# A reshaped attention interleaved with the last expert of a mixture, gates by GpSimd's power, and a spectral recurrence with both directions per lane

**Trace summary.** One profiled execution on the slowest core, in us unless ns is written; L12 is line 12 of the kernel. 1 busy time (PEld: TensorE's weight loads), 2 busy tenths in 40 slices (PEclk: granted clock), 3 DMA queues, 4 the chain that ended last, 5 costly groups with the idle time before them and its releaser, 6 DMA issues.

```text
span 675.0 us, 9770 instructions
## 1 busy us (share of the span) xinstructions
PE 593.6 (88%) x3408; PEld 525.4 (78%) x3408; DVE 426.3 (63%) x889; ACT 360.9 (53%) x660; POOL 181.4 (27%) x264
## 2 busy tenths in 40 slices
PE   5797978698779888979999999987669999999997
PEld 4666566467467776868999999974466899999996
DVE  0384662635666665573867766667854787776965
ACT  0172553123367768464777776643415477777661
POOL 3001000110157775100000000010010897867530
PEclk9898997597779998779999999999578999999999
DMA  8980000630306600002633333200000353343000
GB/s 287 340 287 19 1 0 1 231 98 0 101 18 135 181 0 1 2 20 60 178 83 92 101 94 90 83 1 1 0 1 23 81 163 94 75 101 99 5 1 30
DMA packets 38548, 53.64 MB, mean 79 GB/s; under 512 B 4442, under 2 KB 30072, under 8 KB 38364
## 3 DMA queue, kind: packets, MB, share of 16 engines
q1 hardware_dynamic: 36188, 51.45, 26.8%
q10 hardware_dynamic: 2032, 1.63, 0.9%
q0 software_dynamic: 288, 0.05, 0.1%
HBM read 50.49 MB, written 3.68 MB: 80 GB/s over the span
## 4 chain that ended last, share of the span: by engine, by line
PE 65%; DVE 17%; ACT 8%; issue 3%; POOL 2%; DMA 2%; SPq 1%; ACTq 1%; DVEq 0%; POOLq 0%
PE P L769 20%; PE P L814 19%; PE P L2025 2%; PE P L1833 2%; DMA patches<-in_patches 2%; PE P L1902 2%; PE P L1945 2%; PE P L778 2%; DVE yn L318 1%; DVE stats L302 1%; POOL pt_lo L1027 1%; PE P L2055 1%; ACT hid_hi L550 1%; PE P L2184 1%; POOL rstd L330 1%
## 5 line engine op out<-in xcount | busy, mean ns | idle before, releaser
L543 ACT ACTIVATE gelus<-P,b1now 128x334 f32<-128x334 f32 x192 | 100.9, 540 | 72.9 <-PE P L769 70.9
L814 PE MATMUL P<-hid_hi,w_parts 128*128 128x334 f32 x576 | 119.8, 316 | 0.0
L330 POOL TENSOR_TENSOR rstd<-varr,neghalf 128x3 f32<-128x3 f32 (+1 forms) x22 | 17.9, 813 | 374.7 <-DVE varr L308 374.6
L710 DVE TENSOR_TENSOR gelus<-gelus,cwB 128x668 f32<-128x668 f32 x84 | 72.9, 879 | 61.3 <-ACT gelus L543 61.2
L814 PEld LDWEIGHTS P<-hid_hi,w_parts 128*128 128x128 f32 x576 | 94.7, 188 | 1.9 <-issue 1.4
L814 PE MATMUL P<-hid_lo,w_parts 128*128 128x334 f32 x384 | 90.1, 316 | 0.0
L716 DVE TENSOR_TENSOR hid_lo<-gelus,hid_hi 128x668 fp32r<-128x668 f32 x96 | 79.1, 871 | 3.2 <-ACT hid_hi L550 3.1
L550 ACT ACTIVATE hid_hi<-gelus 128x668 fp32r<-128x668 f32 x96 | 68.0, 755 | 11.2 <-DVE gelus L710 11.1
L1027 POOL TENSOR_TENSOR pt_lo<-pt,pt_hi 128x668 fp32r<-128x668 f32 (+1 forms) x36 | 59.3, 1648 | 40.0 <-ACT pt_hi L1186 39.9
L814 PEld LDWEIGHTS P<-hid_lo,w_parts 128*128 128x128 f32 x384 | 65.4, 189 | 0.0
L769 PE MATMUL P<-x_hi,w1a_hi 128*128 128x334 f32 x192 | 63.4, 330 | 1.3 <-ACT gelus L543 1.0
(11 more groups left out here) (322 smaller groups left out, 1128.2 us busy)
## 6 DMA issues: line engine op xcount, KB each, us to landing
raw<-in_w SPq DMA_DIRECT2D x16, 576.0 KB, 5.8
raw<-in_w SPq DMA_DIRECT2D x16, 384.0 KB, 3.7
raw<-in_w SPq DMA_DIRECT2D x32, 192.0 KB, 4.9
cwB<-cw_rows SPq DMA_DIRECT2D x28, 167.0 KB, 3.1
k_group<-k_start SPq DMA_DIRECT2D x3, 1002.0 KB, 7.0
patches<-in_patches SPq DMA_DIRECT2D x2, 1280.0 KB, 11.9
vst<-v_start SPq DMA_DIRECT2D x1, 2304.0 KB, 8.5
wqkv<-in_qkv_w SPq DMA_DIRECT2D x1, 1536.0 KB, 13.8
```

Of the source, the lines that this page charges most:

```text
L330: nc.gpsimd.tensor_tensor(rstd[:, t], varr[:, t], neghalf[:, t], ALU.pow).then_inc(s("ln_rstd"), 1)
L543: nc.scalar.activation(gelus[b][:, c, :], P[:, (6 * b + c) % 4, 0:NP], ACT.Gelu if moe == 0 else ACT.Gelu_apprx_tanh, bias=b1now[par][:, c ...
L710: nc.vector.tensor_tensor(both, both, weight.unsqueeze(1).broadcast_to([128, 2, NP]), ALU.mult).then_inc(s("moe_scaled"), 1)
L814: last = mm(dst, w, x_, start=False, stop=(done and n >= 3 and c == HC - 1))
```

**Timings so far.**

- time, median of 3 runs: 675.17 us
- the profiled execution: 676.79 us, span 675.0 us
- mean granted TensorE clock: 0.916
- TensorE busy: 593.6 us (88%)
- VectorE busy: 426.3 us (63%)
- ScalarE busy: 360.9 us (53%)
- GpSimd busy: 181.4 us (27%)

**Reference program.**

```python
h = h + retention(layernorm(h), ...)                 # scores * decay, then values
h = h + mixture_0(layernorm(h), ...)                 # softmax attention of 12 heads, layernorm, 8 experts
h = h + attention_1(layernorm(h), ...)
h = h + mixture_1(layernorm(h), ...)                 # 8 experts and spectral features

# attention_1: G=2 groups, HG=4 heads, HD=24
q = (x @ Wq).reshape(b, 1, n, G, HD).transpose(0, 3, 1, 2, 4)
kv = (x @ Wkv).reshape(b, n, 2, G, HG, HD).transpose(2, 0, 3, 4, 1, 5)
attn = einsum('bghnd,bghne->bghde', kv[0] * SCALE, kv[1])
attn = softmax(attn, axis=-1)
out = einsum('bghde,bgne->bghnd', attn, q[:, :, 0])
out = out.transpose(0, 2, 1, 3, 4).reshape(b, n, c)   # the reshaped form: token and head mix
return out @ Wproj + bproj

# the mixtures: top 2 of 8, gates that are the softmax of the two best logits
he = gelu(t @ w1[e] + b1[e]); out += cw[:, e] * (he @ w2[e] + b2[e])

# spectral features of mixture_1, two directions of a recurrence over the 333 tokens
a = (-2 + clip(x @ v_w + v_b, -3, 3)) - 1j
d[0] = a[0]; d[i] = a[i] - 1 / d[i-1]                 # and e likewise from the other end
G = 1 / (d + e - a); feats = clip([G.real, G.imag], -10, 10)
return ffn_out + bk_scale * (feats @ out_w + out_b)
```

**Modification.**

- The last expert of the first mixture leaves `moe_tensor` and its order is written out: hidden and outputs of image 0, then image 1's hidden products with image 0's turning and attention among them; image 1's attention lies among the first hidden products of the second mixture.
- The attention's head product takes context and query as plain fp32 (before: high and low parts side by side in a padded, broadcast copy `atS`). It is made of 32x32 pieces, every fourth token at a time, each written where the reshaped layout wants it (`head_pieces`), so that an image's result lies in three banks and goes out in three copies by ScalarE. Before, each of the 16 units of both images went out in four copies, one for each quarter, half of them on ScalarE and half on VectorE.
- Gates of both mixtures are taken from the two best logits; all but the first come from GpSimd's power of e (`gate_power`) and not from ScalarE's exponential. Two small activations load ScalarE's tables in advance.
- The spectral recurrence holds both directions in one lane (42 lanes of 16 steps in place of 72 of 19), the input product makes two sequences in place of four, and sum, inverse and clamp are done in the 42 lanes, with GpSimd's power in place of VectorE's reciprocal.
- At the first mixture's beginning the last attention steps come before the hidden chunks, the low parts of image 0 go to GpSimd, biases and first outputs come earlier. Normalisations write no second copy of the upper 64 channels. The remainders of the query and key weights come after the retention's values.

```diff
+KV_BANKS = (4, 5, 3, 3, 4, 5)
+Q1_BANKS = ((4, 5), (6, 7))
+CTX_BANKS = (2, 0)
+HEAD1_BANKS = ((3, 4, 5), (5, 6, 7))
+OUT1_BANKS = (2, 6, 7, 5, 6, 7)
...
-        def reshuffled(u, quarter):
-            b, first = u // 8, (u % 8) * N
+        def head_pieces(u, quarter):
+            first = u * N
             skip = (quarter - first) % 4
-            n = (N - skip + 3) // 4
-            m = (first + skip - quarter) // 4
-            part = slice(32 * quarter, 32 * quarter + 32)
-            return mixed[part, b, m:m + n], P[part, 4 + u % 4, skip:skip + 4 * (n - 1) + 1:4]
+            m, n = (first + skip - quarter) // 4, (N - skip + 3) // 4
+            for j in range(3):
+                low, high = max(m, 256 * j), min(m + n, 256 * (j + 1))
+                if low < high:
+                    yield j, slice(low - 256 * j, high - 256 * j), skip + 4 * (low - m), skip + 4 * (high - 1 - m) + 1
...
+        def gate_exp(act):
+            act.wait_ge(s("moe_gate_in"), 1)
+            nc.scalar.activation(gtmp[:, 0:3], gtmp[:, 0:3], ACT.Exp).then_inc(s("moe_gate_exp"), 1)
+        def gate_power(pool, moe, b):
+            t = slice(3 * b, 3 * b + 3)
+            pool.wait_ge(s("moe_gate_in"), B * moe + b + 1)
+            nc.gpsimd.tensor_tensor(gtmp[:, t], euler[:, t], gtmp[:, t], ALU.pow).then_inc(s("moe_gate_exp"), 1)
...
             for i in range(CL):
-                new, p1, p2 = sE[:, i + 2], sE[:, i + 1], sE[:, i]
-                link(g.tensor_tensor(sprod, p1, wide(sa_seg[:, i:i + 1].unsqueeze(2), shape), ALU.mult))
-                link(g.tensor_tensor(sprod, sprod, p2, ALU.subtract))
-                step(g.tensor_tensor(new[:, :, 0], sprod[:, :, 0], p1[:, :, 1], ALU.add))
-                link(g.tensor_tensor(new[:, :, 1], sprod[:, :, 1], p1[:, :, 0], ALU.subtract))
-            last = sE[:, CL + 1, 1]
-            link(g.tensor_tensor(snorm[:, 0:2], last, last, ALU.mult))
-            link(g.tensor_tensor(snorm[:, 2:3], snorm[:, 0:1], snorm[:, 1:2], ALU.add))
-            link(g.tensor_tensor(snorm[:, 3:4], snorm[:, 2:3], powers[:, 1, 0:1], ALU.pow))
-            link(g.tensor_scalar(snorm[:, 4:5], snorm[:, 3:4], -1.0, 0.0, ALU.mult, ALU.add))
+                last, before = sE[:, i + 1], sE[:, i]
+                step(g.tensor_tensor(sprod, last[:, :, :, ::-1], wide(ss[:, i].unsqueeze(2), shape), ALU.mult))
+                link(g.tensor_tensor(splus, last, before, ALU.add))
+                link(g.tensor_tensor(sE[:, i + 2], splus, sprod, ALU.add))
...
             if moe == 0:
+                biases(pe, moe, 0)
                 pe.wait_ge(s("moe_gelu"), 4)
                 xturn(pe, "ln2_1", IMAGE[1], 2)
+                outputs(pe, moe, 0, 0, 0, (0, 1))
                 gate_logits(pe, moe, 1)
...
+            else:
+                biases(pe, moe, 0)
+                outputs(pe, moe, 0, 0, 0, (0, 1, 2, 3))
+                pe.wait_ge(s("x_hi"), 2 * B * (X_TURN["ffn1"] + 1))
+                gate_logits(pe, moe, 1)
+                for b in range(B):
+                    for p, k in ((slice(0, 128), 0), (slice(0, 64), 1)):
+                        last = mm(P[0:B, 6, 0:N], wgate[p, k, 16 + B * b:16 + B * b + B], xf[p, k, b * NP:b * NP + N],
+                                  start=(b == 0 and k == 0), stop=(b == B - 1 and k == 1))
+                last.then_inc(s("spec_v"), 1)
+                outputs(pe, moe, 0, 0, 0, (4, 5))
...
+            hidden_low(pool, 0, 0, 0, 0, nc.gpsimd)
             for tag in ("ln2_1", "att1_0", "att1_1", "ffn1_0", "ffn1_1"):
                 prstd(pool, tag)
-                if tag == "att1_1":
-                    pool.wait_ge(s("moe_y"), B * EXPERTS)
+                if tag == "ln2_1":
+                    hidden_low(pool, 0, 0, 0, 1, nc.gpsimd)
+                    hidden_low(pool, 0, 0, 0, 2, nc.gpsimd)
+                    gate_power(pool, 0, 1)
+                if tag == "ffn1_0":
+                    gate_power(pool, 1, 0)
+                if tag == "ffn1_1":
+                    gate_power(pool, 1, 1)
+                if tag == "ln2_1":
+                    pool.wait_ge(s("moe_y"), 1)
                     nc.gpsimd.memset(at, 0.0).then_inc(s("at_zeroed"), 1)
-                    pad_columns = atS.rearrange("p b g h q d -> p (b g h q) d")[:, :, HD1:32]
-                    nc.gpsimd.tensor_copy(pad_columns, xf[:, 0, N:NP].unsqueeze(1).broadcast_to([128, B * G1 * HG * 4, 32 - HD1]))\
-                        .then_inc(s("at_zeroed"), 1)
+                    nc.gpsimd.memset(atT[:, :, G1 * CH:], 0.0).then_inc(s("at_zeroed"), 1)
...
             def heads(b):
-                for u in range(8 * b, 8 * b + 8, 2):
-                    act.wait_ge(s("heads1"), u + 1)
-                    for quarter in range(4):
-                        dst, src = reshuffled(u, quarter)
-                        last = nc.scalar.activation(dst, src, ACT.Copy)
-                    last.then_inc(s("heads1_even"), 1)
+                for j in range(3):
+                    act.wait_ge(s("heads1"), 3 * b + j + 1)
+                    cols = slice(256 * j, min(256 * (j + 1), 2 * N))
+                    nc.scalar.activation(mixed[:, b, cols], P[:, HEAD1_BANKS[b][j], 0:cols.stop - cols.start], ACT.Copy).then_inc(s("mixed_out"), 1)
...
             aevacuate(act, "att1", (0,))
+            hidden_high(act, 0, LAST, 1, 1)
+            nc.scalar.activation(tables[:, 0:1], signs[:, 0:1], ACT.Exp)
+            hidden_high(act, 0, LAST, 1, 2)
+            key_values(0)
+            context_exp(0)
+            y_out(act, 0, 1, (0,))
             queries(0)
-            key_values(0)
+            weights_hi(act, 1, 0, 0, (0, 1))
+            heads(0)
             aevacuate(act, "att1", (1,))
             key_values(1)
-            context_exp(0)
+            xevacuate(act, "ffn1", 0, 2, None)
+            context_exp(1)
             queries(1)
-            context_exp(1)
-            heads(0)
+            nc.scalar.activation(tables[:, 1:2], signs[:, 0:1], ACT.Gelu_apprx_tanh)
+            hidden_bias(act, 1, 0, 0)
+            gelu(act, 1, 0, 0, 0, 0)
+            gelu(act, 1, 0, 0, 0, 1)
             heads(1)
+            gate_out(act, 1, 0)
+            gelu(act, 1, 0, 0, 0, 2)
+            gelu(act, 1, 0, 0, 0, 3)
+            weights_hi(act, 1, 0, 0, (2,))
+            gelu(act, 1, 0, 0, 0, 4)
+            gelu(act, 1, 0, 0, 0, 5)
+            for q in range(HC // 2):
+                hidden_high(act, 1, 0, 0, q)
+            xevacuate(act, "ffn1", 1, 6, None)
             moe_act(act, 1)
...
             def first_image_on():
                 y_out(dve, 0, 0, (1,))
                 mixed_in(0)
-                layernorm(dve, "att1_0", yn, h)
+                layernorm_stats(dve, "att1_0", h)
+                hidden_scaled(dve, 0, LAST, 1, 1, 0)
+                layernorm_apply(dve, "att1_0", yn, h)
+                hidden_scaled(dve, 0, LAST, 1, 1, 1)
+                hidden_low(dve, 0, LAST, 1, 0)
+                hidden_scaled(dve, 0, LAST, 1, 1, 2)
+                hidden_low(dve, 0, LAST, 1, 1)
+                hidden_low(dve, 0, LAST, 1, 2)
             moe_vector(dve, 0, residual_in, first_image_on)
...
                 dve.wait_ge(s("at_turned"), b + 1)
-                srcs = [P[:, 1, g * CH:(g + 1) * CH].rearrange("p (h o d) -> p h o d", h=HG, o=1).broadcast_to([128, HG, 4, HD1])
-                        for g in range(G1)]
-                for g in range(G1):
-                    v.tensor_copy(atS[:, b, g, :, :, 0:HD1], srcs[g]).then_inc(s("at_hi"), 1)
-                for g in range(G1):
-                    dve.wait_ge(s("at_hi"), G1 * b + g + 1)
-                    for r in (slice(32, 64), slice(96, 128)):
-                        dst = atS[r, b, g, :, :, 0:HD1]
-                        v.tensor_tensor(dst, srcs[g][r], dst.bitcast(F32), ALU.subtract).then_inc(s("at_spread"), 1)
-            def heads_out(b):
-                for u in range(8 * b + 1, 8 * b + 8, 2):
-                    dve.wait_ge(s("heads1"), u + 1)
-                    for quarter in range(4):
-                        dst, src = reshuffled(u, quarter)
-                        last = v.tensor_copy(dst, src)
-                    last.then_inc(s("heads1_odd"), 1)
+                v.tensor_copy(atT[:, b, 0:G1 * CH], P[:, 1, 0:G1 * CH]).then_inc(s("at_spread"), 1)
...
-            query_lows(0)
+            attention_bias(0)
             context_scores(0)
             context_softmax(0)
-            query_lows(1)
+            y_out(dve, 0, 1, (1,))
+            context_spread(0)
+            mixed_in(1)
+            layernorm(dve, "att1_1", yn, h)
+            attended(0)
+            attention_bias(1)
+            weights_lo(dve, 1, 0, 0, (0,))
+            dve.wait_ge(s("turned"), 2 * B * TURN["att1"] + 2)
+            layernorm_apply(dve, "ffn1_0", yn, x2)
+            weights_lo(dve, 1, 0, 0, (1,))
             context_scores(1)
-            context_spread(0)
+            xlo(dve, "ffn1", 0)
```

(175 more changed lines are left out.)

390 lines of the change are left out of this document (166 added, 224 removed).

**After the run.** Faster: a run takes 5.2% less time than it did.

The kernel after took 643.66 us in the median of 4 runs (638.79 to 644.87), the one before 676.09 us beside it: a ratio of 0.948 (95% interval 0.939 to 0.958), 32 us. Forecast were 656 us and a range of 644 to 668; the median lies 0.3 us under that range. The profiled execution took 644.87 us, span 642.9 us; the granted clock rose from 0.916 to 0.946, TensorE is busy 587.1 us where it was 593.6, VectorE 394.3 us where it was 426.3.

A forecast was written before the change was run, and what follows sets the result against it. TensorE is full inside both mixtures, so gains come only at their edges: 15 + 5 + 2.5 - 4 - 7, about 12 us between them, plus 4 and 3 earlier; 675 - 19 = 656 us, 8 in 10 between 644 and 668.

The forecast's parts named there:

- waits removed: Between the two mixtures: TensorE waits of 9.7, 3.5 and 1.9 us for VectorE copies, sums and transposed inputs go, about 15 us.
- lost clock: Between the mixtures, 470 to 510 us, granted clocks 0.57 and 0.75: more steady work gives back some 5 us.
- spectral input product: Boundary between the mixtures: the 5.12 us product halves with two sequences instead of four, 2.5 us less.
- more head products: Attention heads at the boundary: 32-row fp32 products in over 32 pieces per image cost an estimated 4 us more on TensorE.
- new waits: Boundary: second image's serial chain outlasts products laid under it, about 7 us, worst before its transposition and first low parts.
- first mixture's beginning: TensorE has nothing to do from 289.6 to 294.1 us; moving products and copies gives perhaps 4 us.
- retention's stage: First weights' remainders moved behind the retention values, and shorter normalisations, give about 3 us.
- serial chain of image 1: Second image's turn, normalise, keys, softmax, heads, projection, normalise, transpose: longer than the products over it, about 7 us of waits.
- next expert's products: Second mixture's start: one image's attention is laid under the next expert's first products, part of removing about 15 us idle.
- spectral recurrence: Under the second mixture, on no step of the chain that ends last: it gets shorter, for nothing.

**Why the forecast of 656 us fell short: the right place, two terms with too much pessimism.**

The forecast took 12 us off at the boundary between the mixtures (15 us of waits removed, 5 of lost clock and 2.5 of the spectral input product, against 4 for more head products and 7 of new waits), 4 at the first mixture's beginning and 3 in the retention's stage. Measured were 20.9, 6.7 and about 5. The profiles of before and after, TensorE's groups at the boundary (busy time, mean of one, idle time before them), first of before, then of after:

```profile
L2215 PE MATMUL P<-q1s,atS 128*128 128x334 f32 x16 | 7.0, 561 | 10.2 <-DVE atS L1655 9.7 <-ACT mixed L1266 0.4
L2227 PE MATMUL P<-w1p,mixed 128*128 128x192 f32 (+1 forms) x24 | 6.2, 428 | 3.5 <-DVE sums L1670 3.5
L2263 PE MATMUL P<-xf,wgate 128*4 128x333 f32 (+1 forms) x16 | 5.3, 441 | 0.0
...
L778 PE MATMUL P<-wgate,xf 128*128 128x8 f32 (+3 forms) x24 | 4.7, 296 | 1.9 <-ACT xf L394 1.9
...
L419 PE MATMUL P<-ident,yn 128*128 128x128 f32 (+1 forms) x12 | 1.7, 282 | 0.0
```

```profile
L2231 PE MATMUL P<-q1s,atT 32*32 32x83 f32 (+8 forms) x160 | 5.2, 289 | 0.0
...
L434 PE MATMUL P<-ident,yn 128*64 128x128 f32 (+3 forms) x24 | 4.4, 283 | 0.8 <-DVE yn L326 0.8
L2241 PE MATMUL P<-w1p,mixed 128*128 128x192 f32 (+1 forms) x24 | 4.3, 331 | 0.0
L769 PE MATMUL P<-wgate,xf 128*128 128x8 f32 (+3 forms) x24 | 3.4, 242 | 0.0
...
L850 PE MATMUL P<-xf,wgate 128*2 128x333 f32 (+1 forms) x8 | 2.7, 440 | 0.0
```

1. **Main cause.** The time left mainly because TensorE hardly waits between the mixtures any more: its waits there went from 19.0 us (9.7 for the spread contexts, 3.5 for residual sums, 1.9 for turned inputs, 3.9 in smaller ones) to 4.4 us; that is 14.6 of the 20.9 us that the boundary gained, and the rest is less or faster work. Two parts of the change are shown to do it. The larger is the last expert's order: with that expert finished before the attention starts, the kernel took 652.3 us in place of 643.7 us and the boundary 110.5 us in place of 101.5 us; with the next expert's products also moved, 654.3 against 642.1 us and 108.5 against 100.4 us. About a third of this is waits, the rest slower work at a lower clock behind them (mean clock 0.92 for 0.98). The other is the cheaper head form: alone in the old order it took the waits from 19.0 to 10.9 us, and gave 4.7 us at the boundary and 7.4 us in the median time (668.1 us, ratio 0.988, 0.980 to 0.996). The rest is 2 to 9 us. In the profiled executions it is 9.1 us, of which 8.4 lie in the first products of the second mixture: with cheaper heads in the old order these ran at a clock of 0.50 to 0.84 with waits for turned inputs and for the first GELU between them, and in the new kernel with the attention still in one block at 1.00. But these two executions lie at opposite ends of their kernels' runs, and the median times leave only 2 to 3 us. The spectral input product gives 2.7 us of it; how much more there is, and which edits give it, stays open.

2. **The step that failed first: new waits.** The forecast removed 15 us of idle time and gave 7 back, for a serial chain of image 1 that would show between products. Net 8, measured 14.6: all waits there are 4.4 us now, none longer than 1.2 us. Image 1's turning and normalisation lie under image 0's heads and projection (2.6 and 2.2 us), and its keys hide image 0's last normalisation. Nor was it the next expert's products that hid the chain, though the forecast counted on them: with all of them put behind the attention the kernel took 642.1 us, no longer than with them between, and its waits at the boundary were 4.6 us.

3. **The other term that failed: heads.** 80 small fp32 products of 32x32 were put at 4 us more than the 16 wide ones. They took 5.2 us where those took 7.0 us, 1.8 us less. Part of this is the clock: the wide ones ran at about 0.50, and with discarded products ahead of them, at clocks near 1.00, they took 4.7 us. So at like clock the small ones cost 0.5 us more, not 4. Their own time hardly follows the clock: 40 took 2.6 us at 1.00 and 2.7 us at 0.52, in one kernel. Why they are not dearer is shown: with the four quarters of the partitions one behind another, not in turn, the same products took 5.7 us per image in place of 2.6, and the kernel 655.6 us. So 4 us more is nearer to the price of products that do not overlap. The Trainium skill, "TensorE: Matmul & The Clock Gate", section "Part 3: Packing small matmuls — row/col tiling", says that products at different 32x32 tile positions run concurrently, measured there at 3.07 times for four row tiles. The traces agree in kind: here four tiles on the diagonal gave 2.2 times (5.7 by 2.6 us).

4. **Nearly right in size.** The spectral input product was to lose 2.5 us and lost 2.6 (5.3 to 2.7 us of busy time). The lost clock was put at 5 us. Taken as one, the hidden products were busy 27.8 us before and 25.3 us after (the five groups of their rows overlap, so their times do not add up), the projection 6.2 and 4.3, the logits 4.7 and 3.4: 5.7 us together. The output products gave 2.0 us back (19.5 to 21.5 us) in the one stretch at 0.66, which leaves 3.7 us. That fall stands behind a wait of TensorE. Not all low clock costs: filling the idle places before the heads with discarded products brought the clock to 1.00 there and the time did not change measurably (ratio 1.001, 0.997 to 1.005), because the chain ran through VectorE's copies there. The Trainium skill, "TensorE: Matmul & The Clock Gate", section "Why this matters for your kernels", warns of idle gaps between bursts of products. The traces agree that the clock falls behind such gaps (image 0's keys took 7.2 us at 0.50 to 0.61 behind one, 4.1 us where hidden products filled it). The run with discarded products adds that the fall must lie on the path to count. One fall stood behind no gap, that to 0.59 behind the heads issued quarter by quarter.

5. **Left out of the sum.** Without the second copy of the upper channels TensorE writes the upper half by six more plain fp32 products (two records each): 24 records in 4.4 us for 12 in 1.7 us, 2.7 us back. With it the ledger nearly closes: -14.6 for waits, -1.8 heads, -2.6 spectral input, -3.7 clock, +2.7 transposes are -20.0 us, measured -20.9; 0.9 us is in smaller groups and overlaps.

6. **Before the boundary** the forecast had 7 us and about 12 came. 6.7 us are at the first mixture's beginning. The forecast took TensorE to have nothing to do there from 289.6 to 294.1 us. That is where the chain that ended last ran through other engines; TensorE's own waits between 290.4 and 296.2 us were 2.8, 0.2 and 1.5 us. Image 1's inputs are turned from 285.0 us on and not from 293.2 us, which is 111.1 and 114.8 us behind the first value products: 3.7 us of the 6.7. Some 5 us are in the retention's stage, of which chance may hold part or all: three executions of the same early code ended it at 169.6 to 178.4 us, five of the new one at 167.5 to 173.9 us. No run undid either part, so what gave them is not shown.

7. **The spectral recurrence** was called free under the second mixture, and it was: the end, from the last hidden products on, took 21.8 us before and 21.9 after.

**What to carry to other kernels.**

Where an attention stands alone between two dense stages, put products of the stage before into it at the places where copies, softmax and normalisation leave TensorE idle; here the first half of such an interleaving already gave all there was, so try each half by itself. Look for the clock behind each wait too: two thirds of what the serial order cost was slower work behind the waits. When two kernels are compared by a stretch of one execution each, look where those executions lie among their runs. Price small products by the tile positions they use and by the order they are issued in, and not by their number alone. And before buying clock with filler products, ask in the chain whether TensorE sets the pace there.

**What was not expected of the hardware.**

Small fp32 products of 32x32 on four diagonal tile positions in turn took 2.6 us for 40 (65 ns each), the same products position by position 5.7 us (143 ns each). In neither order did their pace follow the granted clock. Position by position, 46 records took 2.7 us at 0.95 and 46 took 2.8 us at 0.50. In turn, in the old order of the work, image 0's 40 products took 2.6 us at 1.00 and image 1's 2.7 us at 0.52:

```profile
475.90:478.60 2.70, 2.63 (x81) 0.52 0.03 6
```

So something else than the clock held them; what, no run here tells. The wide products in their place did follow it (7.0 us at about 0.50, 4.7 us near 1.00). Behind the position-by-position heads of image 0 the clock was 0.59, though TensorE had been busy throughout; behind those in turn it was 1.00 in the kernel after, but 0.55 in the kernel with both halves of the interleaving undone, where waits stood ahead of the heads. So the order alone does not decide it.
